# Turning x, W2 and W1 by DMA instead of TensorE, and moving the sums of the complex weights, in an attention and feed-forward kernel

## The diff under test

The DMA queue of SyncE turns normalized x, W2 and W1 straight from SBUF to SBUF; the transposes of these on TensorE and their evictions go. x gets a fourth load buffer. W1 is turned as a whole into V's last eight tiles (where W2 lay) instead of through a ring of two, and the product of b2 with it becomes two groups of 512 columns. All four chunks of the complex weights' sums go to VectorE: one after the first two evictions of W3 (chunk 0), two in the A stage, and one operation at a time in the V tiles after it. In the fold, b3's product comes third and not first. The loads of b4 and the biases move behind the last x tile.

```diff
-    fold = ([(8, 0)] + [(m, 0) for m in range(4)] + [(8, 1)] + [(m, 1) for m in range(4)]
+    fold = ([(0, 0), (1, 0), (8, 0), (2, 0), (3, 0), (8, 1)] + [(m, 1) for m in range(4)]
...
-        for k in range(3):
+        for k in range(4):
             e.dma_start(xg[k], x_d[rows(k), :]).then_inc(d_xg[k], 16)
-        for k in range(3, NT):
-            e.wait_ge(s_lnap, k - 2)
-            e.dma_start(xg[k % 3], x_d[rows(k), :]).then_inc(d_xg[k % 3], 16)
...
+        for k in range(NT):
+            e.wait_ge(s_lnap, k + 1)
+            e.dma_start_transpose(XT[:, :, rows(k)], xnn[k % 2]).then_inc(d_xt[k % 2], 16)
+            if k + 4 < NT:
+                e.dma_start(xg[k % 4], x_d[rows(k + 4), :]).then_inc(d_xg[k % 4], 16)
+            if 4 <= k < 12:
+                if k == 4:
+                    e.wait_ge(d_w2, 64)
+                    e.wait_ge(s_w34e, 18)
+                e.dma_start_transpose(W2T[:, :, rows(k - 4)], W2raw[:, k - 4, :]
+                                      ).then_inc(d_w2t, 16)
+            elif 13 <= k < 17:
+                if k == 13:
+                    e.wait_ge(d_w1, 64)
+                    e.wait_ge(d_w2t, 128)
+                for m in (2 * (k - 13), 2 * (k - 13) + 1):
+                    e.dma_start_transpose(W1T[:, :, rows(m)], W1raw[:, m, :]
+                                          ).then_inc(d_w1t, 16)
...
-        e.wait_ge(s_g2x, 2)
-        e.wait_ge(s_g1x, 2)
-        weight_products(e, 1, 1, 1, s_wpl, 0)
...
             e.wait_ge(s_nmr, k + 1)
             if k >= 2:
-                e.wait_ge(s_xtp, k - 1)
-            e.tensor_scalar(xnn[k % 2], xg[k % 3], rstd[:, k:k + 1], nmr[:, k:k + 1],
+                e.wait_ge(d_xt[k % 2], 16 * (k // 2))
+            e.tensor_scalar(xnn[k % 2], xg[k % 4], rstd[:, k:k + 1], nmr[:, k:k + 1],
                             ALU.mult, ALU.add).then_inc(s_lnap, 1)
...
+        evict_w3(0)
         e.tensor_copy(b1c[:, :], bps[:, 0:8]).then_inc(s_rep, 1)
...
+        evict_w3(2)
         e.wait_ge(s_g2x, 2)
-        e.wait_ge(s_g1x, 1)
-        weight_products(e, 0, 0, 0, s_wdv, 0)
-        evict_w3(0)
-        evict_w3(2)
-        weight_products(e, 0, 0, 1, s_wdv, 7)
+        e.wait_ge(s_g1x, 2)
+        weight_ops(0, 7)
         evict_w3(4)
         evict_w3(6)
...
         e.wait_ge(s_cm, 1)
-        e.tensor_copy(cc[:, :], bank[3][:, 0:9]).then_inc(s_c, 1)
-        e.wait_ge(s_g1x, 2)
-        weight_products(e, 0, 1, 0, s_wdv, 14)
...
+        e.tensor_copy(cc[:, :], bank[2][:, 0:9]).then_inc(s_c, 1)
+        weight_ops(7, 12)
+        for h in range(2):
+            e.wait_ge(s_ubm, 2)
+            e.tensor_copy(ub[:, 512 * h:512 * (h + 1)], bank[2 + h]).then_inc(s_ub, 1)
+        weight_ops(12, 21)
...
         for k in range(AFOLD, NT):
             step(k)
+            if k < AFOLD + 7:
+                weight_op(21 + k - AFOLD)
...
         def v_tile(k):
-            q = sq_xn(k)
-            e.wait_ge(s_pt[q % 2], q // 2 + 1)
+            e.wait_ge(d_xt[k % 2], 16 * (k // 2 + 1))
...
-        xn_tps(0)
-        xn_tps(1)
-
         for k in range(AFOLD):
-            xn_tps(k + 2)
             v_tile(k)
...
-        e.wait_ge(d_w2, 64)
-        for m in range(8):
-            w2_tps(m)
-        e.wait_ge(d_w1, 64)
-        w1_tps(0)
-        w1_tps(1)
+        e.wait_ge(d_w2t, 128)
+        e.wait_ge(s_pt[0], 4)
+        e.wait_ge(s_pt[1], 4)
...
+        e.wait_ge(d_w1t, 128)
         for m in range(8):
...
                     mm = e.matmul(big[(m + 1) % 2][:, h * 512:(h + 1) * 512],
-                                  wring[m % 2][:, j, :], W2T[:, j, h * 512:(h + 1) * 512],
+                                  W1T[:, j, rows(m)], W2T[:, j, h * 512:(h + 1) * 512],
                                   start=(j == 0), stop=(j == 7))
             mm.then_inc(s_am, 1)
-            if m + 2 < 8:
-                w1_tps(m + 2)
```

More of the change, by code:

```diff
@@ L80, in build_nc @@
     rrv = E(nc.sbuf_tensor("rrv", [128, 1], F32))
-    xg = [S[:, 0:1024], S[:, 1024:2048], xr[:, 0, :]]
+    xg = [S[:, 0:1024], S[:, 1024:2048], xr[:, 0, :], Et[:, 2048:4096].bitcast(F32)]
     b4_in = xr[:, 1, :]
@@ L90, in build_nc @@
     W1raw = A
+    W1T = V[:, 24:32, :]
     W3T = XT[:, :, 3072:4096]
@@ L99, in build_nc @@
     xnn = [Et[:, 0:1024], Et[:, 1024:2048]]
-    wring = [Et[:, 2048:3072].rearrange("p (j n) -> p j n", j=8),
-             Et[:, 3072:4096].rearrange("p (j n) -> p j n", j=8)]
     aflat = A[:, :, :].rearrange("p a n -> p (a n)").bitcast(F32)
@@ L118, in build_nc @@
     gtf = GT[:, :, :].rearrange("p a n -> p (a n)").bitcast(F32)
-    wacc, wtmp = [[w.rearrange("p (q b e) -> p q b e", q=2, b=32) for w in
-                   (gtf[:, 1024 * v:1024 * (v + 1)], XT[:, v, 1024:3072].bitcast(F32))]
-                  for v in range(2)]
+    wacc, wtmp = [gtf[:, 1024 * v:1024 * (v + 1)]
+                  .rearrange("p (q b e) -> p q b e", q=2, b=32) for v in range(2)]
     rep = ub[:, :].bitcast(BF16).rearrange("p (s j n) -> p s j n", s=2, j=8)
@@ L145, in build_nc @@
     s_gtp, s_w3tp, s_w34m = sem("gtp"), sem("w3tp"), sem("w34m")
-    s_xtp, s_vmm, s_w2tp, s_w1tp = sem("xtp"), sem("vmm"), sem("w2tp"), sem("w1tp")
+    s_vmm = sem("vmm")
     s_cm, s_am, s_ubm = sem("cm"), sem("am"), sem("ubm")
@@ L166, in build_nc @@
     s_id, s_nsc, s_lnap, s_wsum, s_cba = sem("id"), sem("nsc"), sem("lnap"), sem("wsum"), sem("cba")
-    s_xs, s_wpl = sem("xs"), sem("wpl")
+    s_xs = sem("xs")
     d_g, d_bb, d_bc = sem("d_g"), sem("d_bb"), sem("d_bc")
@@ L172, in build_nc @@
     d_w3 = [sem(f"d_w3{k}") for k in range(4)]
-    d_xg = [sem(f"d_xg{k}") for k in range(3)]
+    d_xg = [sem(f"d_xg{k}") for k in range(4)]
+    d_xt = [sem("d_xt0"), sem("d_xt1")]
+    d_w2t, d_w1t = sem("d_w2t"), sem("d_w1t")
     d_xr = [sem("d_xr0"), sem("d_xr1")]
@@ L176, in build_nc @@
     d_out = [sem("d_out0"), sem("d_out1")]
[L179 to L186, removed]
     def rows(k):
         return slice(k * 128, (k + 1) * 128)
[L191 to L213, removed]
     def sync_program(e):
@@ L222, in sync_program @@
         e.wait_ge(d_w3[2], 16)
-        for k in range(3):
+        for k in range(4):
             e.dma_start(xg[k], x_d[rows(k), :]).then_inc(d_xg[k], 16)
-        for k in range(3, NT):
-            e.wait_ge(s_lnap, k - 2)
-            e.dma_start(xg[k % 3], x_d[rows(k), :]).then_inc(d_xg[k % 3], 16)
[L228 to L235, removed]
+        for k in range(NT):
[16 more added lines that the diff above has]
+                                          ).then_inc(d_w1t, 16)
+        e.dma_start(b4_in, bass.AP(b4_d.tensor, 0, [[0, 128], [1, 1024]])).then_inc(d_bb, 16)
+        e.wait_ge(s_wdv, 28)
+        e.dma_start(bias_in[:, 0:512], bass.AP(br_d.tensor, 0, [[0, 128], [1, 512]])
+                    ).then_inc(d_bb, 16)
+        e.dma_start(bias_in[:, 512:1024], bass.AP(bi_d.tensor, 0, [[0, 128], [1, 512]])
+                    ).then_inc(d_bb, 16)
         e.wait_ge(s_lnap, NT)
@@ L310, in gpsimd_program @@
                 load_pair(W1raw, w1_d, (k - 5) // 2, d_w1)
-        e.wait_ge(s_wdv, 21)
-        e.wait_ge(s_wpl, 7)
+        e.wait_ge(s_wdv, 28)
         e.tensor_tensor(Wf[:, :, 1024:1536], Wf[:, :, 0:512], Wf[:, :, 512:1024],
@@ L320, in gpsimd_program @@
             if i == 0:
-                e.wait_ge(s_pt[0], sq_xn(NT - 2) // 2 + 1)
-                e.wait_ge(s_pt[1], sq_xn(NT - 1) // 2 + 1)
+                e.wait_ge(d_xt[0], 16 * (NT // 2))
+                e.wait_ge(d_xt[1], 16 * (NT // 2))
             else:
@@ L333, in stats @@
             s = k % 4
-            e.wait_ge(d_xg[k % 3], 16 * (k // 3 + 1))
-            e.bn_stats(bn6[:, s, 0:6], xg[k % 3][:, 0:512]).then_inc(s_bns, 1)
-            e.bn_stats(bn6[:, s, 6:12], xg[k % 3][:, 512:1024]).then_inc(s_bns, 1)
+            e.wait_ge(d_xg[k % 4], 16 * (k // 4 + 1))
+            e.bn_stats(bn6[:, s, 0:6], xg[k % 4][:, 0:512]).then_inc(s_bns, 1)
+            e.bn_stats(bn6[:, s, 6:12], xg[k % 4][:, 512:1024]).then_inc(s_bns, 1)
             e.wait_ge(s_bns, 2 * k + 2)
@@ L345, in shift @@
                             ALU.mult, ALU.mult).then_inc(s_nmr, 1)
-        def evict_xn(k):
-            e.wait_ge(s_xtp, k + 1)
-            e.tensor_copy(XT[:, :, rows(k)], pt[0]).then_inc(s_pt[0], 1)
         def step(k):
@@ L353, in step @@
                 shift(k + 3)
-            if k + 2 < NT and k % 2 == 0:
-                evict_xn(k + 2)
             if k + 4 < NT:
@@ L361, in evict_w3, with weight_op, weight_ops @@
             e.tensor_copy(W3T[:, :, rows(m)], pt[0]).then_inc(s_pt[0], 1)
+        def weight_op(n):
+            chunk, i = divmod(n, 7)
+            ri, qp = divmod(chunk, 2)
+            ws = [128, 2, 32, 16]
+            qs = slice(2 * qp, 2 * qp + 2)
+            if n:
+                e.wait_ge(s_wdv, n)
+            if i == 0 or i % 2 == 1:
+                c = (i + 1) // 2
+                e.tensor_tensor(wtmp if i else wacc,
```

(79 more changed lines are left out.)

## What the kernel has to compute

```python
xn = _layernorm(x, axis=-1)
x = x + attn(xn, W1, b1, W2, b2, W3, b3, W4, b4) + ffn(xn, G1_R, G2_R, G1_I, G2_I, bias_real, bias_imag)

def attn(x, ...):            # one head of width 1024
    Q = x @ W1 + b1;  K = x @ W2 + b2;  V = x @ W3 + b3
    attn = softmax((Q @ K^T) / 32, axis=-1)
    return (attn @ V) @ W4 + b4

def ffn(x, ...):             # complex weights, 512 x 512 each
    W = einsum('abcd,cefg->abefdg', G1, G2).reshape(512, 512)   # real and imaginary
    out_real = x_real @ W_real.T - x_imag @ W_imag.T + bias_real
    out_imag = x_real @ W_imag.T + x_imag @ W_real.T + bias_imag
```

## Baseline

| | us |
|---|---|
| median of 3 runs | 1338.63 (1338.13 to 1339.32) |
| the profiled execution, its own time | 1338.55 |
| span of its slowest core | 1337.0 |
| TensorE busy in the span | 1292.3 (97%) |
| VectorE, ScalarE, GpSimd busy | 541.2, 342.1, 187.7 |
| DMA engines, the queue of the hardware's dynamic transfers | 24.9% of 16 engines |
| DMA engines, the queue of the software's dynamic transfers | 4.2% of 16 engines |

### Profiler output for the unedited kernel

One profiled execution on the slowest core, in us unless ns is written; L12 is line 12 of the kernel. 1 busy time (PEld: TensorE's weight loads), 2 busy tenths in 40 slices (PEclk: granted clock), 3 DMA queues, 4 the chain that ended last, 5 costly groups with the idle time before them and its releaser, 6 DMA issues.

```text
span 1337.0 us, 17000 instructions; the slowest of 8 cores (1333.7 to 1337.0 us)
## 1 busy us (share of the span) xinstructions
PE 1292.3 (97%) x6382; PEld 602.8 (45%) x6382; DVE 541.2 (40%) x864; ACT 342.1 (26%) x475; POOL 187.7 (14%) x126
## 2 busy tenths in 40 slices
PE   3899899989999999999999999999999999999998
PEld 2445555434444444444444444444444444444443
DVE  5555535354314441444144414441444144414442
ACT  1344334322221222112211231123211321132111
POOL 7043013211101110111011101110111011101110
PEclk8899999999999999999999999999999999999999
DMA  9277023122322222222222222222222222322222
GB/s 136 71 180 182 33 68 123 32 33 63 73 54 64 63 66 60 64 63 64 63 64 63 63 63 63 64 63 63 64 63 63 63 64 63 63 53 75 63 63 63
DMA packets 153440, 94.47 MB, mean 71 GB/s; under 512 B 135416, under 2 KB 137488, under 8 KB 153360
## 3 DMA queue, kind: packets, MB, share of 16 engines
q1 hardware_dynamic: 148016, 85.00, 24.9%
q0 software_dynamic: 5344, 8.39, 4.2%
HBM read 51.43 MB, written 16.78 MB: 51 GB/s over the span
## 4 chain that ended last, share of the span: by engine, by line
PE 95%; DVE 3%; issue 1%; DMA 0%; ACT 0%; SPq 0%; POOL 0%; DVEq 0%; ACTq 0%; POOLq 0%
PE ring L772 33%; PE po L814 32%; PE ring L658 8%; PE pf L641 4%; PE po L641 4%; PE pf L799 2%; PE pf L792 2%; PE pf L785 2%; PE ring L613 2%; DVE GT L200 1%; PE po L693 1%; PE pf L693 1%; PE po L839 1%; PE po L749 1%; PE pf L749 1%
## 5 line engine op out<-in xcount | busy, mean ns | idle before, releaser
L772 PE MATMUL ring<-XT,GT 128*128 128x512 bf16 x2048 | 449.1, 380 | 4.4 <-ACT Et L598 4.4
L814 PE MATMUL po<-V,ET 128*128 128x512 bf16 x1984 | 438.3, 379 | 0.0
L772 PEld LDWEIGHTS ring<-XT,GT 128*128 128x128 bf16 x2048 | 200.8, 98 | 247.5 <-issue 7.2
L814 PEld LDWEIGHTS po<-V,ET 128*128 128x128 bf16 x1984 | 194.1, 98 | 234.1
L458 DVE TENSOR_REDUCE mx<-ring 128x1 f32<-128x512 f32 x256 | 176.8, 691 | 218.6 <-PE ring L772 218.4
L484 DVE SCALAR_TENSOR_TENSOR xr<-po,rrv,xr 128x1024 f32<-128x1024 f32 x31 | 39.8, 1284 | 420.5 <-PE po L814 420.5
L328 POOL TENSOR_TENSOR xr<-xr,cb 128x1024 f32<-128x1024 f32 x32 | 75.0, 2343 | 949.8 <-DVE junk L463 949.8
L593 ACT ACTIVATE S<-ring 128x512 f32<-128x512 f32 x128 | 76.4, 597 | 426.4 <-DVE mx L458 426.4
L598 ACT ACTIVATE Et<-ring,ngm 128x2048 bf16<-128x2048 f32 x32 | 62.9, 1967 | 301.2 <-DVE ngm L477 301.2
L658 PE MATMUL ring<-XT,A 128*128 128x512 bf16 x512 | 111.8, 379 | 0.0
L658 PEld LDWEIGHTS ring<-XT,A 128*128 128x128 bf16 x512 | 50.1, 98 | 60.4
(11 more groups left out here) (105 smaller groups left out, 729.1 us busy)
## 6 DMA issues: line engine op xcount, KB each, us to landing
xr<-x SPq DMA_DIRECT2D x42, 512.0 KB, 3.5
out<-xr SPq DMA_DIRECT2D x31, 512.0 KB, 2.6
S<-x SPq DMA_DIRECT2D x22, 512.0 KB, 4.5
V<-W POOLq DMA_DIRECT2D x8, 512.0 KB, 20.4
V<-W POOLq DMA_DIRECT2D x2, 1024.0 KB, 17.2
A<-W POOLq DMA_DIRECT2D x4, 512.0 KB, 7.8
ET<-Et SPq DMA_TRANSPOSE x64, 4.6
xr<-b SPq DMA_DIRECT2D x1, 512.0 KB, 5.7
```

Of the source, the lines that this page charges most:

```text
L772: mm = e.matmul(bank[tb % 4], GT[:, c, rows(i % 4)], XT[:, c, tb * 512:(tb + 1) * 512], start=(c == 0), stop=(c == 7))
L814: mm = e.matmul(po[:, v * 512:(v + 1) * 512], ET[:, i % 2, tj, :], V[:, tj, v * 512:(v + 1) * 512], start=(tj == 16), stop=(tj == 15))
```

## Forecast, written ahead of the run

TensorE was taken to bound the part ahead of the row loop, with turning becoming the V stage's limit; 42 us gross less 20 us of DMA waiting gave 22 us net, so 1316 us, range 1298 to 1334.

## On the chip

The kernel needs nearly the same time, 0.27% less.

| | before | after |
|---|---|---|
| median, us | 1338.74 (1338.13 to 1340.31, 9 runs) | 1334.79 (1332.5 to 1338.3, 9 runs) |
| ratio | | 0.9973, 95% interval 0.9962 to 0.9984 |
| span of the slowest core in the profile, us | 1337.0 | 1333.0 |
| first V tile begins, us | 77.56 | 55.91 |
| 16th V tile ends, us | 141.1 | 147.3 |

The change made the kernel faster by 0.27%, 4 us, where 1316 us, 22 us less, was forecast. The row loop takes as long as before (1075.0 us from its beginning to the end of the span, then 1075.6), so all of the gain lies in the first part. The first V tile begins 21.6 us earlier, and all of that and more is gone by the 17th.

The account below looks back on a forecast made before the run.

Parts of the forecast that it names:

- The start of the fold: Evicting the first turned W3 tile before the weight sums removes most of TensorE's 15.62 us wait there: 14 us credited.
- The reason given for TensorE's wait at the start of the fold: TensorE waits 15.62 us, to 38.62 us, because VectorE makes two chunks of weight sums before evicting the first turned W3 tile.
- The turning taken from TensorE: Ahead of the row loop, TensorE sheds turning of x (14.4 us), W2 with its evictions (8.3) and W1 (3.6).
- The gross gain: Savings ahead of the row loop before any charge for DMA: 42 us.
- the charge for waiting on DMA: New waiting on DMA engines ahead of the row loop, after overlap with the fold's end and A stage: 20 us.
- The forecast's own sum: Before the A stage, 32 turns, 12 x tiles and six weight pairs: 84 us of DMA against 55 us of V tiles.
- the prices of the forecast: Time of all DMA engines: about 1.4 us per 256 KB turn, 1.75 per x tile, 3 per weight pair.
- the strongest way to the other side: A 128x1024 turn costs as much as a 128x2048 one; 32 turns add 45 us, ending at 1350 us or above.

## Looking back

### Why the prediction was wrong

**The cause.** In the changed kernel the first 16 V tiles and the start of the A stage run at the pace of the 16 DMA engines. Between the issue of the first turn, at 51.0 us, and the landing of the last of W1, at 155.2 us, the DMA engines carried 33 turns, 17 x loads and six weight loads in 104 us; TensorE's own work there is 4 us at the end of the fold, 55 us of V tiles and 2 us more. So the A stage began at 155.4 us, although the first V tile began 21.6 us earlier than before, and nearly all of the gain was given back. What the runs show for it: with the turns of W2 and W1 left out the kernel took 1310.3 us against 1334.8; with the same number of turns but half the bytes in each x load, 1322.1; with six weight loads moved to where the DMA engines had free time, 1322.1; and with the early start alone and all turning on TensorE, 1321.6. A deeper ring of normalized tiles did not help (1339.2), so the ring is not the limit. Taking the x loads out of SyncE's queue did not help either (1366.4); what clears that queue is that halving the loads' bytes, and moving the weight loads, each took 13 us off while SyncE issued the same transfers in the same order.

**Point by point.**
- The start of the fold, credited with 14 us and about 2 us more, part of it for the first tile: right in kind and too small. The first V tile moved from 77.56 to 55.91 us, 21.6 us: the fold ended 18.7 us earlier, and the first tile's own wait fell by 3.0. Alone, without the turning by DMA, this part gave 18 us at the end.
- The reason given for TensorE's wait at the start of the fold, two chunks of sums on VectorE ahead of the first eviction, is misread: VectorE made one chunk there, and GpSimd made another at the same time. The record shows more. While GpSimd worked on its chunk, VectorE's products and sums took 2.9 to 3.2 us each, and after it 1.23 us for the same shape in the same kernel (L200, the products):

```profile
33.37 3.17 DVE L200 TENSOR_TENSOR GT<-Wf,junk 128x1024 f32<-128x1024 f32 x1
...
49.37 1.23 DVE L200 TENSOR_TENSOR GT<-Wf,junk 128x1024 f32<-128x1024 f32 x1
```

So the chunk took 20 us ahead of the eviction, and in the changed kernel, where GpSimd has none, a chunk took 9 us. Taking GpSimd's chunk away can thus be a second part of the early start, beside the order; no run separates the two.

- The turning taken from TensorE (14.4 us for x, 8.3 for W2, 3.6 for W1, 26 us in all): right. TensorE shed 8.4 us in the first 16 V tiles (63.6 before, 16 times 3.45 = 55.2 now), 11.1 around the A stage (46.0 before; 41.1 now, of which 6.2 is a wait), and 5.8 between the 17th V tile and the row loop (74.9 to 69.1): 25.3 us. The gross gain was thus 46.9 us, where 42 was forecast.
- The step that failed is the charge for waiting on DMA: "Some of it overlaps the end of the fold and the A stage hides more, so I charge 20 us of new waiting on DMA". The measured waiting is 42.3 us: 36.1 in the 16 V tiles (91.3 us for 55.2 of work, the slower clock after waits included) and 6.2 ahead of the A stage. 46.9 less 42.3 is 4.6 us, and the row loop begins 4.5 us earlier.
- Two things were wrong in that step. The forecast's own sum, 84 us of DMA against 55 us of V tiles, already made 29, and it was cut to 20 for overlap of which only 4 us is there: the first turn needs the first tile's statistics, which VectorE begins behind its last eviction of W3 (at 44.98 us) and ScalarE takes up behind an eviction of the fold (at 48.76), so turning began at 51.0 us, 4 us before the fold ended, and from 45 to 51 us the DMA engines were busy 0.03; and the A stage can hide nothing ahead of itself, as it waits for the last turn of W1. And the sum was short: it held 32 turns and 12 x loads, but the last turns of W1 stand in the queue behind 17 x turns and 17 x loads. With the prices of the forecast (1.4 us a turn, 1.75 an x load, 3 a weight pair) 33 turns, 17 loads and six pairs make 94 us, not 84, and 104 were measured. Of the ten us between, about 2 are free DMA time from 51 to 60 us (busy 0.78, then 0.77); the rest is not accounted for.
- The prices, 1.4 us a turn and 1.75 an x load, were near: leaving out 16 turns brought the A stage 24.3 us forward, at least 1.5 us each (TensorE set the end of that stretch), and by an estimate 1.7, if the loads cost what was forecast and all of the ten us between 94 and 104 were the turns'; halving 17 x loads brought it 13.2 us forward, 0.8 us for half a load. So the strongest way to the other side, a small turn that costs as much as a large one, 2.8 us, did not happen.

The Trainium skill's page "VectorE: DVE Perf Modes", section "Rules for kernel authors", has a 128x128 transpose on TensorE where PSUM will do as a destination, and by DMA otherwise. The runs agree for this stage: with the same early start, turning on TensorE ends at 1321.6 us and turning by DMA at 1334.8.

### What to carry to other kernels

Work that is moved from the limiting engine to the DMA engines is free only in stages where these have time to spare in that stage: add up their work between the first transfer that can be issued and the last one that is waited for, with everything that stands ahead of it in the queue, and compare it with the engine's work in the same stretch. Take off nothing for overlap unless a row shows what runs meanwhile. Where a change has two parts, price each by itself: here one part gained 18 us and the other gave 13 to 15 of them back.

### What was unexpected of the hardware

- With the x loads on GpSimd's queue, beside the weight loads, and only the turns on SyncE's, the DMA engines were shown busy 1.12 to 1.23 while they moved 143 to 151 GB/s from 60 to 120 us; with turns and x loads on SyncE's queue, as in the changed kernel, they moved 193 to 221 GB/s at 0.99 to 1.07. An x tile's turn took 6.1 us to land (median) against 4.2. The Trainium skill, "DMA: Bandwidth & Descriptors", section "Issuing engines are not separate DMA queues", says that transfers from all issuing engines run on the same 16 engines; the run agrees in that moving the x loads to the other queue brought no bandwidth, and here it took some away. The cause was not looked into.
- A turn's issue holds SyncE for 1.22 us at the least and for up to 7.46 us while the DMA engines are full, so a queue that looks busy in the chain of waits may only show the pressure from behind it.
- In the kernel before, a product or sum of 128x1024 elements took VectorE 2.9 to 3.2 us while GpSimd ran such operations too, and 1.23 us when it did not. Why was not looked into.
